# Mamba2 block and LoRA feed-forward on one core: decay differences on GpSimd, clamp and exponential of half a chunk's heads at once on ScalarE

### What is the reference?

```python
dA = jnp.swapaxes(dtc, 2, 3) * A[None, None, :, None]
cs = jnp.cumsum(dA, axis=-1)
seg = cs[..., :, None] - cs[..., None, :]
tri = jnp.tril(jnp.ones((L, L), dtype=bool))
Lmat = jnp.where(tri, jnp.exp(seg), 0.0)
scores = jnp.einsum('bclhn,bcshn->bchls', Cc, Bc) * Lmat
Ydiag = jnp.einsum('bchls,bcshp->bclhp', scores, xdt)
...
```

### What was edited?

GpSimd makes the differences of the sums: for each half of the heads it subtracts, in place in `pm`, the copied sums from the partition's own, which it reads as an operand that is broadcast along the tokens. In the steps c = 0 and 1 it does so after the third weight slice, in c = 2 and 3 after the slices. ScalarE then clamps 128x1024 in one instruction without scale or bias; the exponential is as before.

```diff
+            def fallen(u, c):
+                d = pair(u, c) % 2
+                pool.wait_ge(s_cs[d], 16 * (pair(u, c) // 2 + 1))
+                if c == 0:
+                    pool.wait_ge(s_gs[u % 2], 16 * (u // 2 + 1))
+                for h in range(2):
+                    part = pm[:, d, h * HH:(h + 1) * HH, :]
+                    own = gs[:, u % 2, R_CS + c, h * HH:(h + 1) * HH].unsqueeze(2).to_broadcast([P, HH, CHUNK])
+                    pool.tensor_tensor(part, own, part, ALU.subtract).then_inc(s_fall, 1)
...
             def step(t, c):
                 u, v, w = step_units(t)
                 ring = [s for s in step_slices(t, c) if s[0] != "out"]
+                follows = next_chunk(t, c)
                 if c < 2:
                     for n, s in enumerate(ring):
                         advance(ahead_of(s))
                         if n == 1 and v is not None:
                             decayed(v, c)
+                        if n == 2 and follows is not None:
+                            fallen(*follows)
...
                     if not ring and v is not None and c + 1 < NC:
                         decayed(v, c)
+                    if follows is not None:
+                        fallen(*follows)
                     if w is not None:
                         rstd(w, c - 2)
                         y_low(w, z, 0)
...
             def decays(u, c):
                 d = pair(u, c) % 2
-                act.wait_ge(s_cs[d], 16 * (pair(u, c) // 2 + 1))
-                if c == 0:
-                    act.wait_ge(s_gs[u % 2], 16 * (u // 2 + 1))
                 for h in range(2):
-                    for n in range(h * HH, (h + 1) * HH):
-                        last = act.activation(pm[:, d, n, :], pm[:, d, n, :], ACT.Relu, bias=gs[:, u % 2, R_CS + c, n:n + 1], scale=-1.0)
-                    last.then_inc(s_rel, 1)
+                    part = pm[:, d, h * HH:(h + 1) * HH, :]
+                    act.wait_ge(s_fall, n_exp[u, c, h])
+                    act.activation(part, part, ACT.Relu).then_inc(s_rel, 1)
                 for h in range(2):
                     part = pm[:, d, h * HH:(h + 1) * HH, :]
                     act.wait_ge(s_rel, n_exp[u, c, h])
```

More of the change, by code:

```diff
@@ L183, in build @@
         n_tap0 = n_csl = blocks
-        s_gsl, s_rel, s_exp, s_btk, s_yhi, s_sq = sem("s_gsl"), sem("s_rel"), sem("s_exp"), sem("s_btk"), sem("s_yhi"), sem("s_sq")
+        s_gsl, s_rel, s_exp, s_fall, s_btk, s_yhi, s_sq = sem("s_gsl"), sem("s_rel"), sem("s_exp"), sem("s_fall"), sem("s_btk"), sem("s_yhi"), sem("s_sq")
         gates = table((u, k) for u in range(NU) for k in range(CT))
```

### What does the profiler show before the change?

How to read it: one execution, slowest core, us unless ns; L and a number is a source line. 1 busy time by engine, 2 the same in 40 slices (tenths; PEclk the granted TensorE clock), 3 DMA queues, 4 the chain that set the end, 5 groups by cost and what they waited for, 6 DMA issues and landing times.

```text
span 2176.4 us, 28364 instructions
## 1 busy us (share of the span) xinstructions
PE 1905.7 (88%) x10064; PEld 1534.3 (70%) x10064; DVE 1450.0 (67%) x2188; ACT 1323.0 (61%) x2532; POOL 813.5 (37%) x632
## 2 busy tenths in 40 slices
PE   5688898989898989989898988898989898789897
PEld 4566777767676767777777777676767676677686
DVE  4487867777776768777767676777777688623312
ACT  4577666675667666675766666656676677323232
POOL 2122434343334333433433342434343334345353
PEclk9799999999999999989999999899999999999999
DMA  3425332333334231523242333222332334113342
GB/s 100 143 90 160 109 93 88 108 97 100 93 109 126 90 107 61 174 80 110 69 136 95 98 99 109 89 97 83 119 116 95 102 102 143 54 47 108 106 116 73
DMA packets 134251, 222.97 MB, mean 102 GB/s; under 512 B 11616, under 2 KB 65632, under 8 KB 125664
## 3 DMA queue, kind: packets, MB, share of 16 engines
q1 hardware_dynamic: 134112, 221.17, 32.7%
HBM read 215.88 MB, written 5.24 MB: 102 GB/s over the span
## 4 chain that ended last, share of the span: by engine, by line
PE 52%; DVE 14%; ACT 9%; issue 5%; POOL 2%; DMA 1%; SPq 0%; POOLq 0%; DVEq 0%; ACTq 0%
PE bank L1190 14%; PE bank L1191 13%; PE bank L1192 13%; ACT pm L640 5%; PE bank L1250 4%; DVE pm L855 3%; PE bank L1260 3%; DVE ssum L906 3%; DVE c_ch L810 1%; ACT pm L645 1%; POOL yT_l L475 1%; PE bank L1244 1%; DMA raw<-w_stream 1%; DVE b_ch L810 1%; ACT sw_h L569 1%
## 5 line engine op out<-in xcount | busy, mean ns | idle before, releaser
L439 POOL TENSOR_TENSOR sw_l<-raw,sw_h 128x512 fp32r<-128x512 f32 x334 | 453.2, 1360 | 825.4 <-ACT sw_h L569 825.2
L1190 PE MATMUL bank<-xT_h,sw_h 128*128 128x512 f32 x1336 | 566.1, 424 | 4.0 <-POOL sw_l L439 2.5
L1191 PE MATMUL bank<-xT_h,sw_l 128*128 128x512 f32 x1336 | 535.3, 401 | 0.0
L1192 PE MATMUL bank<-xT_l,sw_h 128*128 128x512 f32 x1336 | 534.4, 400 | 0.0
L810 DVE SCALAR_TENSOR_TENSOR x_ch<-bank,cpar,x_ch 128x511 f32<-128x511 f32 (+2 forms) x384 | 286.8, 747 | 78.4 <-ACT x_ch L617 69.2
L1190 PEld LDWEIGHTS bank<-xT_h,sw_h 128*128 128x128 f32 x1336 | 262.2, 196 | 77.2 <-issue 24.9
L640 ACT ACTIVATE pm<-pm,gs 128x128 f32<-128x128 f32 x1024 | 306.1, 388 | 0.0
L1191 PEld LDWEIGHTS bank<-xT_h,sw_l 128*128 128x128 f32 x1336 | 262.4, 196 | 57.6 <-issue 7.2
L1192 PEld LDWEIGHTS bank<-xT_l,sw_h 128*128 128x128 f32 x1336 | 259.9, 195 | 58.6
L855 DVE TENSOR_TENSOR pm<-pm,cb 128x1024 f32<-128x1024 f32 x128 | 171.2, 1378 | 187.5 <-ACT pm L645 187.4
L1250 PE MATMUL bank<-pm,xdt 128*64 128x128 f32 x2048 | 164.9, 311 | 136.2 <-DVE pm L855 135.9
(11 more groups left out here) (116 smaller groups left out, 2575.7 us busy)
## 6 DMA issues: line engine op xcount, KB each, us to landing
raw<-w_stream SPq DMA_DIRECT2D x352, 256.0 KB, 3.2
pm<-css SPq DMA_DIRECT2D x64, 1024.0 KB, 6.9
ebc<-ecs SPq DMA_DIRECT2D x96, 256.0 KB, 4.3
raw<-f_stream SPq DMA_DIRECT2D x92, 256.0 KB, 2.9
acc<-x_in SPq DMA_DIRECT2D x8, 256.0 KB, 5.0
gsd<-acc SPq DMA_DIRECT2D x2, 1024.0 KB, 4.4
gs<-gsd SPq DMA_DIRECT2D x16, 128.0 KB, 4.5
x_ch<-x_in SPq DMA_DIRECT2D x8, 256.0 KB, 3.6
```

Source lines behind the costliest of these rows:

```text
L439: pool.tensor_tensor(sw_l[:, d, :], src, sw_h[:, d, :].bitcast(fp32), ALU.subtract).then_inc(s_lo, 1)
L1190: pe.matmul(to, lh, rh, start=first, stop=False)
L1191: pe.matmul(to, ll, rh, start=False, stop=False)
L1192: return pe.matmul(to, lh, rl, start=False, stop=last)
```

### How long did it take before?

| | |
|---|---|
| median of 3 runs | 2179.38 us (2177.99 to 2179.95) |
| profiled execution | 2179.12 us, span 2176.4 us |
| TensorE matmul busy | 1905.7 us, 88% |
| VectorE busy | 1450.0 us, 67% |
| ScalarE busy | 1323.0 us, 61% |
| GpSimd busy | 813.5 us, 37% |
| mean granted TensorE clock | 0.94 of full speed |

### What happened to the run time?

Run time went up by 3.6%.

The changed kernel is slower: 2258.68 us median (2255.08 to 2261.2) against 2179.39 us, a ratio of 1.0364 with a 95% interval of 1.0346 to 1.0382. The profiled execution has a span of 2256.2 us, 79.8 us more than before.

The account below looks back on a forecast made before the run. The prediction took TensorE, busy for 88% of the span, as the bound, with its idle time to win. Its terms, 2179 - 88 - 15 + 32 + 10, gave 2118 us; it forecast 2116 us, range 2080 to 2165 us.

Parts of the forecast that it names:

- The bound, and where the clamp counts: TensorE's idle time before the product with the decays: shorter clamps win 2.75 us in 32 of 64 chunks, 88 us.
- 15 us more for the clock: Across the kernel, less idling may return some granted clock, counted as a gain of 15 us.
- GpSimd's own time: Subtractions on GpSimd: 3.8 us per chunk, 243 us in all; GpSimd busy only 37%, copies landing some us before.
- The 10 us for weight slices that come late: A cost of 10 us added to the sum for weight slices that come late.
- What the subtractions do to VectorE: In a unit's last step, four small VectorE operations slow beside the subtractions: about 2 us x 16 = 32 us lost.
- VectorE's lateness in the first two steps is absorbed: In a unit's first two steps, the 32 chunks that wait for the decays leave VectorE's lateness room; no cost counted.
- That gain and cost add: Gains and costs were summed as separate terms: 2179 - 88 - 15 + 32 + 10 = 2118 us.
- The way to the other side: Half of GpSimd's 243 us holds VectorE up on the path: 122 us lost, end about 2213 us; chance of slower 0.09.

### Why was the prediction wrong?

Main cause: the four small operations that end y on VectorE read `x_ch` and `ytmp`, both in SBUF, and each of them waits for the GpSimd instruction that runs at that moment: in the trace of the changed kernel the 207 of them that overlap no GpSimd instruction take 347 ns on average, the 177 that do 1543 ns. The subtractions were put exactly beside them, and their total rose from 169.7 to 321.7 us, on the path. With the subtractions in the same place but `ytmp` replaced by a PSUM operand, the kernel took 2055.6 us instead of 2258.7; in the kernel before the same replacement is worth 15 us.

**The bound, and where the clamp counts: right.** The prediction took TensorE's idle time before the product with the decays as what could be won, in half of the chunks, and 32 x 2.75 = 88 us for it. The waits stood behind the steps c = 0 and 1, before the products of the second and third chunk (54.3 and 79.6 us of the 135.9). They fell to 48.8 us, by 87 us, and with the larger clamp but no subtractions the kernel took 2084.7 us, 97 us under the one before. The prediction had 15 us more for the clock; the granted clock of that run was 0.96 against 0.94, and TensorE's busy time fell by 22 us. Gain with clock was 103 us predicted, 97 measured. (4.78 - 2.00 is 2.78 us and not 2.75, and the terms add up to 2118 us, where 2116 was forecast; neither matters.)

**GpSimd's own time: right.** 243 us were predicted for the subtractions and 249.7 measured, the copies landed in time (15.6 us of waiting), and GpSimd's results were not late: TensorE's wait for the low part of y fell from 26.0 to 7.7 us. The 10 us for weight slices that come late did not come about: TensorE's wait for their low parts was 2.5 us before and after.

**What the subtractions do to VectorE: the step that failed.** The prediction saw the mechanism, in four operations that took 3.62 us beside GpSimd instead of 1.14, but charged it only to the last step of a unit, with 2 us x 16 = 32 us (its own row gives 3.62 - 1.14 = 2.48 us). Two things were wrong with that term.

The size: the row was read as a slowing down. It is waiting, once for each small instruction. While GpSimd has a row of instructions ready, each small operation of 0.34 us gets through only between two of them: the four took 6.89 us from 937.61 us on in the timeline after, beside four GpSimd instructions that ended at 944.37 us. Over the 16 units the mean of a step's first group of four went from 1.2 to 4.9 us in the last step, 3.7 us and not 2.

The place: in the third step (c = 2) the subtractions are also called right behind the weight slices, and the group went from 1.8 to 4.9 us there. The prediction had nothing for this step. VectorE's sums of squares stand directly behind, TensorE waits for them before it goes on, and that wait rose from 10.3 to 102.9 us, 55.1 us of it in the third step and 47.8 in the last. Both groups of four counted, their time rose by 45 us in the third step and by 56 us in the last, 101 us against the 32 predicted; with the subtractions moved away from the group in these two steps alone the kernel took 2132.0 us, 127 us less. Of these, 71 us are TensorE's busy time (1960.4 to 1889.4 us), at a mean granted clock of 0.96 instead of 0.92.

**VectorE's lateness in the first two steps is absorbed: right only in part.** The prediction held that the wait for the decays leaves room for it. In the step c = 0 the four read PSUM and are not held up; in c = 1 the two groups of four took 51 us more in all. TensorE's wait of 31.1 us for a bank that VectorE's convolution had not read out lies in that step; it is in neither the kernel before nor the one with `ytmp` replaced by PSUM. Moving the subtractions in these steps as well, on top of the last two steps, brought 16 us, though they then held up the gate's multiply. How much of the 51 us was absorbed stays open.

**That gain and cost add: wrong.** With the subtractions and a clamp head by head, which without scale and bias already saves about half of ScalarE's clamp time, the kernel took 2267.4 us. The larger clamp then saves ScalarE 83 us more and was worth 9 us: TensorE's wait for the product fell by 40 us and that for the sums of squares rose by 29. Once VectorE is held up, the time saved on ScalarE is in the main waited for at the sums of squares.

**The way to the other side: right in kind.** It had half of GpSimd's new work hold up VectorE, 122 us on the path, and an end at 2213 us. VectorE was held up for 152 us, and the path also lost clock: the granted clock, 1.00 before one of the waits for the sums of squares, was 0.50 in the 5.8 us behind it, and TensorE's busy time rose by 55 us for the same matmuls. That part, over two thirds of the 80 us more, was in no term of the sum, which had the clock as a gain. The chance of 0.09 for this side was too low for a case whose own rows held the price.

The rule that fits these rows stands in the Trainium skill, page "SBUF — State Buffer", section "Who interferes with whom": a VectorE instruction with two SBUF inputs contends with a GpSimd instruction that reads SBUF, while one with at most one SBUF input, outside the two-port performance modes, does not contend. The section calls the lock on the shared ports exclusive; that whoever issues first has them for its whole length it says of VectorE's two-port modes, and the traces show the same here, for four small operations that each ended just after a GpSimd instruction. They agree on the rest as well: 898 ns on average with both operands in SBUF, and 342 ns with one in PSUM beside the same GpSimd work.

### What carries over to other kernels?

Before work is moved to GpSimd, look which VectorE instructions will stand beside it, and count for each that reads SBUF twice the length of one whole GpSimd instruction, as long as GpSimd has one ready that reads SBUF too: many small ones in a row pay it many times. Then ask what stands behind them on the path. If they must meet, put one operand into PSUM (here the change then won 112 to 114 us, 2055.6 against 2169.5 us without it, where it had lost 79 us) or let GpSimd wait until they have passed, which cost one more semaphore wait and made the change a gain: 2132 us with that wait alone, 2116 us with the other subtractions moved too.

### What did the runs show that was not expected?

VectorE and GpSimd took turns instruction by instruction, as the timeline after shows (start, duration, operation):

```profile
937.38 1.89 POOL L470 TENSOR_TENSOR xdec<-xdt,gs 128x1024 f32<-128x1024 f32 x1
937.61 6.89 DVE L886 SCALAR_TENSOR_TENSOR x_ch<-x_ch,cpar,ytmp 128x128 f32<-128x128 f32 x4
...
939.24 1.31 POOL L439 TENSOR_TENSOR sw_l<-raw,sw_h 128x512 fp32r<-128x512 f32 x1
...
940.52 3.85 POOL L481 TENSOR_TENSOR pm<-gs,pm 128x1024 f32<-128x1024 f32 x2
```

GpSimd's instructions ran on without a gap, each at about its normal length (1.89, 1.31, 1.94, 1.94 us), and the four small VectorE operations ended one by one behind them, after 1.81, 1.36, 1.98 and 1.98 us. So the small ones lose most, and the long ones little: 1.97 us for a subtraction on average, with 1.89 us as the shortest. Beside a longer VectorE instruction GpSimd waits too: with the sum of y in PSUM, two subtractions beside the gate's multiply of 128x512 took 4.20 us instead of 3.85.

A wait of 3.35 us on TensorE was followed by 5.8 us at a granted clock of 0.50, though the engine was busy for 5.79 us of them; the matmuls on the state took 2.06 us for eight there, and 1.05 us at full clock.
